# Stacks of three first pairs loaded during earlier batches, 24 early double maxima, identity turned into the empty output bank

## The chip, the cores and the metric

The kernel runs on one core of one Trainium2 chip. The time is in device microseconds (us), as the median of several executions. Five engines work side by side: TensorE (PE, matmuls; its weight loads are PEld), VectorE (DVE), ScalarE (ACT), GpSimd (POOL) and SyncE (SP, which here only issues DMA transfers).

## The reference

For `x` of 8 batches, 1024 tokens and 256 features:

```python
xn = _layernorm(x)
q, k, v = ((xn @ W.T).reshape(B, S, H, Hd) for W in (Wq, Wk, Wv))      # 16 heads of 16
attn = softmax(einsum('bqhd,bkhd->bhqk', q, k) / sqrt(256))
a = einsum('bhqk,bkhd->bqhd', attn, v).reshape(B, S, D)
h = relu(xn @ quantize(W1).T + b1)                                      # 1024 hidden
out = x + a + h @ quantize(W2).T + b2                                   # quantize: -1, 0, 1
```

## The kernel before

**Part A** (`part_a`) goes through the 8 batches, each in two halves `u` of 512 tokens. In a half PE does, for `m` = 0 to 3, two hidden tiles (`hidden`, line 639) and one tile of queries or keys (line 682), then four tiles of values (line 700), transposes of the next half's input (line 622), and four token tiles of the second feed-forward product (line 722). Products are made of a high and a low part of each operand, so ACT writes the high part out of PSUM and DVE the rest: `hl` (line 561) for the hidden tiles, `qk_st` (line 564) for queries and keys. At the head of a half, DVE makes the statistics of the next half's `x` (`variances`, line 459), and these stand in its queue ahead of the half's first `hl`. POOL adds `x` and `b2` into `Y` (line 370). SP stores each tile of queries and keys to the DRAM tensor `qk_parts` (line 324), the values to `v_pairs` (line 328), and then loads the `x` of a later half (line 293). The bodies run first batch, loop over the middle batches, last batch (`looped`).

**Part B** (`part_b`) goes through 64 pairs of heads. A pair's queries and keys lie in two tiles of 128 partitions, `q_stack` and `k_stack`, called its stacks; head `a` = 0 lies in rows 0 to 49, head 1 in rows 64 to 113. Eight transfers load them from `qk_parts` (`load_stacks`, lines 154 and 155), and rows of `k_stack` that have to be 1 come from a POOL memset of the whole tile ahead of the loads. Four tiles of stacks turn in a ring. A pair is 8 steps `t`; in each, PE makes 4 tiles of scores (line 1046), ACT their exponentials (line 931), and PE the products with the values (line 1066, into the one bank `po` = `ps_out`, two steps late: LAG). The softmax needs each query's maximum first. For that PE makes the scores a second time, turned the other way (`max_matmul`, line 176; 32 tiles in a pair), and DVE reduces each (line 983). These maxima run ahead: in steps 0 to 3 of pair j for the second half of pair j+1, in steps 4 to 7 for the first half of pair j+2. At step 4 (`TURN`) DVE joins the 32 columns (line 990), PE turns them into rows (line 1074), and DMAs put them into `q_stack`.

What runs ahead in pairs 0 and 1 has no place in that order. So batch 7, the last of part A, takes **early twos** between its own work: `early_two(n)` on PE makes two of these tiles into two neighbouring banks of part A's PSUM, and `early_maxima(n)` on DVE reduces both in one instruction (line 539). `n` 0 to 15 are pair 0, from 16 on pair 1. A two waits until DVE has taken an earlier one (`max_taken`), and the first until its stacks are there (`stacks_loaded`). There are 20; the other 12 of pair 1 (24 tiles) are made up in steps 0 to 3 of pair 0 (`catch_up`: three twos in a step, where a regular step has two). The stacks of pairs 0 and 1 share memory with the raw feed-forward weights (`wf_raw`), which are dead after the first batch. POOL's memsets of their `k_stack` and SP's 16 loads stand at the head of the last batch's body, on SP ahead of that batch's stores:

```python
if last:
    for m in range(MT):
        sp.wait_ge(qk_stored[m], 64)
    for r in range(EARLY_PAIRS):
        first_stacks(r)
```

The products' bank `po` is zeroed by a DVE memset at the start of part B (line 999), since rows that no product writes are copied and turned with the rest; the first product waits for it (`out_zeroed`).

Of the kernel before, what the change touches and what calls it, by code (L numbers as in the profile page):

```python
# [41 lines left out]
UN = 4  # L42
# [15 lines left out]
EARLY_PAIRS = 2  # L58
EARLY_TWOS = 20
# [59 lines left out]
class Shared:  # L119


    def __init__(self, nc, ctx):
# [4 lines left out]
        with ExitStack() as early:  # L127
            self.wf_raw = [early.enter_context(nc.sbuf_tensor(name, [P, DH * FF], F32))
                           for name in ("w1_raw", "w2_raw")]

# [17 lines left out]
def load_stacks(eng, qk_d, q_stack, k_stack, head, a, done):  # L148

    for qk, st in ((0, q_stack), (1, k_stack)):  # L150
        two = qk_d[qk, bass.ds(head, 1)][0]
        src = two[0].unsqueeze(0).broadcast_to([2, HD, S]) if qk == 0 else two
        row = HALF * a
        eng.dma_start(st[row:row + 2 * HD, :].bitcast(F32), src).then_inc(done, 16)
        eng.dma_start(st[row + 2 * HD:row + QROWS, :].bitcast(F32), two[1 - qk]).then_inc(done, 16)
# [24 lines left out]
def part_a(nc, x, wqkt, wvt, w1t, w2t, b1t, b2, qk_d, v_d, shared):  # L180
    with ExitStack() as ctx:  # L181
# [7 lines left out]
        wqk_raw = sb("wqk_raw", [P, DH, 2 * D])  # L189
# [6 lines left out]
        wf_raw = shared.wf_raw  # L196
        w1q = sb("w1q", [P, DH, FF], F32R)
        wqk = [sb("wqk_hi", [P, DH, 2 * D], F32R), sb("wqk_lo", [P, DH, 2 * D], F32R)]
        mag = sb("mag", [P, 1024])
# [81 lines left out]
        def early_banks(n):  # L281

            if n < 4 or 9 <= n < 15 or n in (17, 19):
                return 6
            return 2 if n < 16 else 4
# [4 lines left out]
        def _(sp):  # L290
# [13 lines left out]
            def first_stacks(r):  # L304

                sp.wait_ge(stacks_set, r + 1)
                for a in range(2):
                    load_stacks(sp, qk_d, qs[r], ks[r], 2 * r + a, a, stacks_loaded[r])

            def body(it, first, last):  # L310
                if last:

                    for m in range(MT):
                        sp.wait_ge(qk_stored[m], 64)
                    for r in range(EARLY_PAIRS):
                        first_stacks(r)
                for u in range(2):
                    for m in range(MT):
# [20 lines left out]
            looped(sp, B, {2 * MT, 2 * TB, 2}, body)  # L339
# [8 lines left out]
        def _(pool):  # L348
# [11 lines left out]
            def body(it, first, last):  # L360
                if last:

                    pool.wait_ge(w_ternary, 2)
                    for r in range(EARLY_PAIRS):
                        constant_rows(r)

                for u in range(2):
# [5 lines left out]
                    op.then_inc(xb_ready, 1)  # L373

# [71 lines left out]
        def _(dve):  # L446
# [87 lines left out]
            def early_maxima(n):  # L534
# [3 lines left out]
                bank = early_banks(n)  # L538
# [12 lines left out]
            def body(it, first, last):  # L551
                for u in range(2):
# [24 lines left out]
                    if last and u == 0:  # L577
                        early_maxima(4)
                        early_maxima(5)
                    if last and u == 1:  # L580
                        early_maxima(TWOS - 1)

                        dve.wait_ge(max_taken, TWOS)
# [5 lines left out]
                    for t2 in range(TB // 2):  # L589
                        if last and u == 0:  # L590
                            for n in ((6,), (7, 8))[t2]:
                                early_maxima(n)
                        if last and u == 1:
                            early_maxima(TWOS + 2 * t2)
                            if t2 == 0:
                                dve.wait_ge(row_hi_ready, 1)
                                nc.vector.scalar_tensor_tensor(mlo[:], ps[0:2 * NT, COLS_BANK, 0:P], -1.0,
                                                               mhi[:].bitcast(F32), ALU.mult,
                                                               ALU.subtract).then_inc(row_lo_ready, 1)
                            else:  # L600
                                early_maxima(TWOS + 3)
# [7 lines left out]
                        if last and u == 1 and t2 == 0:  # L609
                            early_maxima(TWOS + 1)  # L610
# [4 lines left out]
        def _(pe):  # L615
# [42 lines left out]
            def body(it, first, last):  # L658
                for u in range(2):

                    wait(pe, xt_lo_ready, it, 2 * DH, DH * (u + 1))
                    for m in range(MT):
                        for f in range(2 * m, 2 * m + 2):
                            if last and u == 1 and f == 0:
                                pe.wait_ge(max_taken, 9)
# [24 lines left out]
                    for t in range(TB):  # L690
                        if t == 0 and last:

                            pe.wait_ge(max_taken, 15 if u else 4)
# [10 lines left out]
                        if last and u == 0 and t % 2:  # L704
                            early_two(4 + t // 2)
                        if last and u == 1 and t == 1:
                            early_two(TWOS - 1)
# [4 lines left out]
                    for t in range(TB):  # L712
                        if last and u == 1 and t == TB - 1:
                            early_two(EARLY_TWOS - 1)
# [13 lines left out]
                        if last and u == 0 and t < TB - 1:  # L728
                            early_two(6 + t)
                        if last and u == 1:  # L730
# [4 lines left out]
                            if t < TB - 1:  # L735
                                early_two(TWOS + t)

            def early_two(n):

                if n == 0:  # L740
                    pe.wait_ge(stacks_loaded[0], EARLY_LOADS)

                    pe.wait_ge(xt_lo_ready, DH * (2 * B - 1))
                elif n == 4:
                    pe.wait_ge(h_ready, FT * (2 * B - 1) - 2)
                elif n == 9:
                    pe.wait_ge(xt_lo_ready, 2 * DH * B)
                elif n == TWOS - 1:
                    pe.wait_ge(h_ready, 2 * FT * B - 2)
                elif n == TWOS:  # L750
# [429 lines left out]
```

## Time and profile before

| | us |
|---|---|
| median of 3 runs | 1726.96 (1725.95 to 1727.94) |
| profiled execution, its own time | 1723.96 |
| its span | 1722.2 |
| PE / DVE / ACT / POOL busy | 1685.7 / 1517.6 / 1377.9 / 201.9 |
| mean granted PE clock | 0.993 of full |

The span lies inside the profiled execution's own time; 1.76 us are around it. Busy time is the union of an engine's instructions; a busy PE is not PE at its peak, since matmuls overlap. All times inside the span count from its start. Part A ends near 434 us and part B takes the rest.

### The profile page before, as it was taken

The numbers are of one execution on the slowest core, as the hardware profiler recorded it, in microseconds if no ns is written. First come the engines' busy times: TensorE is split into PE (matmuls) and PEld (weight loads), VectorE is DVE, ScalarE is ACT, GpSimd is POOL, SyncE is SP. The second block draws the span as 40 slices with busy tenths as digits, with TensorE's granted clock in tenths as the row PEclk, the third lists the DMA queues.
The fourth block names the chain that finished last, engine by engine and source line by source line (L and its number), as shares of the span: only waits on it lengthen the run. The fifth ranks groups of instructions, "written<-read, shape, count | busy, mean of one in ns | idle before, by whom it ended". The sixth has DMA issues, their size and how long they took to land.

```text
span 1722.2 us, 42709 instructions
## 1 busy us (share of the span) xinstructions
PE 1685.7 (98%) x15044; PEld 922.2 (54%) x15044; DVE 1517.6 (88%) x2770; ACT 1377.9 (80%) x2683; POOL 201.9 (12%) x346
## 2 busy tenths in 40 slices
PE   6999999989999999999999999999999999999998
PEld 5899888877444444444444444444444444444443
DVE  7655666566999999999999999999999999999991
ACT  5655665554688888888898888898888889888897
POOL 2111011100011010101101111101111110111011
PEclk9999999999899999999999999999999999999999
DMA  4344434443211112211212121212221221211110
GB/s 148 118 128 146 130 117 129 141 136 99 71 48 58 46 57 54 67 49 58 57 45 65 56 62 45 57 46 64 56 61 46 58 57 52 68 49 58 46 36 14
DMA packets 79090, 124.67 MB, mean 72 GB/s; under 512 B 11488, under 2 KB 47712, under 8 KB 78944
## 3 DMA queue, kind: packets, MB, share of 16 engines
q1 hardware_dynamic: 76640, 114.21, 22.6%
q0 software_dynamic: 2304, 8.39, 1.6%
q8 instruction: 107, 1.75, 0.4%
q14 instruction: 39, 0.32, 0.1%
HBM read 70.65 MB, written 50.86 MB: 71 GB/s over the span
## 4 chain that ended last, share of the span: by engine, by line
PE 51%; DVE 15%; issue 8%; DVEq 1%; POOL 0%; ACT 0%
PE ps_out L1066 21%; DVE max_halves L983 15%; PE ps_scores L1046 15%; PE ps_maxima L176 12%; PE ps_maxima L1081 2%; DVEq L99 1%; PE ps_maxima L1074 0%; DVE max_cols L990 0%; DVEq L114 0%; POOL out L918 0%; POOL Y L914 0%; POOL o_norm L902 0%; ACT o_t L952 0%; DVE rec L997 0%; ACT turned L945 0%
## 5 line engine op out<-in xcount | busy, mean ns | idle before, releaser
L983 DVE TENSOR_REDUCE max_halves<-ps_maxima 128x1 f32<-128x512 f32 x2008 | 1222.6, 682 | 7.9 <-PE ps_maxima L176 1.0
L931 ACT ACTIVATE probs<-ps_scores 128x512 f32<-128x512 f32 x2048 | 1081.9, 600 | 122.8 <-PE ps_scores L1046 100.3
L1046 PE MATMUL ps_scores<-q_stack,k_stack 50*128 50x512 f32 x2048 | 715.1, 442 | 1.1 <-PEq L181 1.1
L176 PE MATMUL ps_maxima<-k_stack,q_stack 48*128 48x512 f32 x2008 | 677.5, 442 | 1.2 <-DVE max_halves L983 1.1
L1066 PE MATMUL ps_out<-probs,v_tile 128*17 128x344 f32 (+3 forms) x8192 | 592.2, 384 | 0.0
L1046 PEld LDWEIGHTS ps_scores<-q_stack,k_stack 50*128 50x128 f32 x2048 | 326.8, 185 | 236.2 <-ACT probs L931 185.3
L176 PEld LDWEIGHTS ps_maxima<-k_stack,q_stack 48*128 48x128 f32 x2008 | 312.7, 185 | 165.9 <-DVE max_halves L983 157.5
L1066 PEld LDWEIGHTS ps_out<-probs,v_tile 128*17 128x17 f32 x8192 | 163.2, 96 | 261.7 <-issue 229.1
L413 ACT ACTIVATE hf<-psA,b1c 128x512 f32<-128x512 f32 x128 | 88.8, 694 | 140.9 <-PE psA L639 139.6
L894 POOL CAST max_hi<-max_neg 16x128 fp32r<-16x128 f32 x63 | 17.6, 279 | 881.3 <-ACT max_neg L938 881.3
L561 DVE TENSOR_TENSOR hl<-hf,hh 128x512 fp32r<-128x512 f32 x128 | 84.1, 687 | 11.9 <-ACT hh L414 11.9
L606 DVE TENSOR_TENSOR Y<-psA,Y 128x256 f32 (+1 forms) x64 | 24.2, 420 | 78.4 <-PE psA L722 78.4
L414 ACT ACTIVATE hh<-psA,b1c 128x512 fp32r<-128x512 f32 x128 | 88.9, 694 | 0.0
L370 POOL TENSOR_TENSOR Y<-xin,b2b 128x256 f32 (+1 forms) x64 | 48.3, 785 | 319.2 <-DMA xin<-x 309.5
L639 PE MATMUL psA<-xt_hi,w1q 128*128 128x512 f32 x256 | 83.4, 408 | 1.7 <-DVE xt_lo L500 1.7
L639 PE MATMUL psA<-xt_lo,w1q 128*128 128x512 f32 x256 | 82.3, 403 | 0.0
L722 PE MATMUL psA<-w2q,hh 128*128 128x256 f32 x512 | 72.5, 284 | 0.0
L722 PE MATMUL psA<-w2q,hl 128*128 128x256 f32 x512 | 70.6, 280 | 0.0
L902 POOL TENSOR_TENSOR o_norm<-turned,rec 128x256 f32<-128x256 f32 x64 | 39.7, 621 | 237.7 <-DVE rec L997 237.7
L722 PEld LDWEIGHTS psA<-w2q,hh 128*128 128x128 f32 x512 | 64.7, 188 | 1.6 <-issue 1.6
L722 PEld LDWEIGHTS psA<-w2q,hl 128*128 128x128 f32 x512 | 64.6, 188 | 0.0
L639 PEld LDWEIGHTS psA<-xt_lo,w1q 128*128 128x128 f32 x256 | 49.4, 193 | 12.3
(84 smaller groups left out, 1008.8 us busy)
## 6 DMA issues: line engine op xcount, KB each, us to landing
qk_parts<-qk_st SPq DMA_DIRECT2D x128, 256.0 KB
q_stack<-qk_parts SPq DMA_DIRECT2D x128, 128.0 KB
k_stack<-qk_parts SPq DMA_DIRECT2D x128, 128.0 KB
v_pairs<-v_st SPq DMA_DIRECT2D x16, 544.0 KB, 6.8
v_tile<-v_pairs SPq DMA_DIRECT2D x64, 136.0 KB
xin<-x SPq DMA_DIRECT2D x16, 512.0 KB, 7.2
q_stack<-qk_parts SPq DMA_DIRECT2D x128, 64.0 KB
k_stack<-qk_parts SPq DMA_DIRECT2D x128, 64.0 KB
```

What stands on the lines that cost most here:

```text
L176: return nc.tensor.matmul(bank, q_stack[rows, qt * P:(qt + 1) * P], k_stack[rows, kh * BANK:(kh + 1) * BANK], start=True, stop=True)
L370: op = nc.gpsimd.tensor_tensor(y_tile(it, u, t), xin[:, u, t, :].rearrange("p (h c) -> p h c", h=DH), b2b[:].rearrange("p (h c) -> p h c", ...
L413: nc.scalar.activation(hf[:, f % 4, :], bank, ACT.Relu, bias=b1c[:, f:f + 1])
L414: nc.scalar.activation(hh[:, f, :], bank, ACT.Relu, bias=b1c[:, f:f + 1]).then_inc(h_ready, 1)
L561: nc.vector.tensor_tensor(hl[:, f, :], hf[:, f % 4, :], hh[:, f, :].bitcast(F32), ALU.subtract).then_inc(hl_ready, 1)
L639: mm = nc.tensor.matmul(ps[:, (f + 2) % 4, :], w1q[:, h, f * P:(f + 1) * P], xt[part][:, h, :], start=(n == 0), stop=(n == 3))
L722: mm = nc.tensor.matmul(ps[:, t // 2, t % 2 * D:(t % 2 + 1) * D], hid[:, f, t * P:(t + 1) * P], w2q[:, f, :], start=(n == 0), stop=(n == 2 ...
L902: nc.gpsimd.tensor_tensor(on[:], turned[:, :, 0:HD], rec[:].unsqueeze(2).broadcast_to([P, 2 * NT, HD]), ALU.mult).then_inc(o_normed, 1)
L931: nc.scalar.activation(pr[:, t % NP, s, :], sc[:, score_bank(it, j, 4 * t + s), :], ACT.Exp, scale=1.0 / D ** 0.5).then_inc(probs_ready, 1)
L983: nc.vector.tensor_reduce(mpart[:, j % 2, s:s + 1], mx[:, max_bank(j, n), :], AX_X, ALU.max).then_inc(maxima_taken, 1)
L1046: nc.tensor.matmul(sc[:, score_bank(it, j, s), :], ks[r][rows, kt * P:(kt + 1) * P], qs[r][rows, qh * BANK:(qh + 1) * BANK], start=True, s ...
L1066: mm = nc.tensor.matmul(po[32 * g:32 * g + VC, cols], vt[:, r, t, a * VC:(a + 1) * VC], pr[:, t % NP, 2 * qh + a, cols], start=(t == 0 and ...
```

## The change

Three pairs are early instead of two, and 24 twos instead of 20. Each pair's eight stack loads are spread over one batch (batches 2, 3 and 4), one after each tile's stores; SP's loop is written out for that. POOL's memsets of three `k_stack` move into the first batch's body, where they wait for the two feed-forward weight matrices to be reduced to -1, 0, 1 (`w_ternary`) and the projection weights to be split (`w_split`). The raw projection weights `wqk_raw` and the scratch `mag` join the memory that stacks share. Places and banks of the twos are set by new tables: in the first half of batch 7 the first two moves from after `m` = 1 to inside `m` = 2, and the second product gets up to two twos after a token tile; the second half has 14 twos instead of 11. In part B, `catch_up` goes: steps 0 to 3 of pair 0 have the regular four tiles of maxima. The memset of `po` and `out_zeroed` go too; in steps 0 and 1 of pair 0, where no products exist yet, PE turns the identity into `po`, three times four 128x128 transposes.

```diff
-EARLY_PAIRS = 2
-EARLY_TWOS = 20
+EARLY_PAIRS = 3
+EARLY_TWOS = 24
...
-        EARLY_HIDDEN = {(0, 2): 1, (0, 3): 3, (1, 0): 9, (1, 1): 11, (1, 2): 13}
-        EARLY_QK = {(0, 1): 0, (0, 2): 2, (1, 0): 10, (1, 1): 12, (1, 2): 14}
...
+        EARLY_HIDDEN = {(0, 2): 0, (0, 3): 1, (1, 0): 10, (1, 1): 12, (1, 2): 14, (1, 3): 16}
+        EARLY_QK = {(1, 0): 11, (1, 1): 13, (1, 2): 15}
+        EARLY_BANKS = (6, 6, 2, 2, 4, 2, 4, 2, 4, 2) + (6,) * 7 + (2, 4, 6, 4, 6, 4, 6)
...
-            def first_stacks(r):
-
-                sp.wait_ge(stacks_set, r + 1)
-                for a in range(2):
-                    load_stacks(sp, qk_d, qs[r], ks[r], 2 * r + a, a, stacks_loaded[r])
+            def first_stack(r, u, m):
+
+                if u == 0 and m == 0:
+                    sp.wait_ge(stacks_set, r + 1)
+                    for n in range(MT):
+                        sp.wait_ge(qk_stored[n], 64)
+                a, n = (MT * u + m) // 4, (MT * u + m) % 4
+                dst, src = stack_loads(qk_d, qs[r], ks[r], 2 * r + a, a)[n]
+                sp.dma_start(dst, src).then_inc(stacks_loaded[r], 16)
...
+                        if 2 <= it < 2 + EARLY_PAIRS:
+                            first_stack(it - 2, u, m)
...
-            looped(sp, B, {2 * MT, 2 * TB, 2}, body)
+            for it in range(B):
+                body(it, it == 0, it == B - 1)
...
+                if first:
+
+                    pool.wait_ge(w_split, 1)
+                    pool.wait_ge(w_ternary, 2)
+                    for r in range(EARLY_PAIRS):
+                        constant_rows(r)
...
-                        if last and u == 0 and t < TB - 1:
-                            early_two(6 + t)
+                        if last and u == 0:
+                            for n in ((4, 5), (6, 7), (8,), ())[t]:
+                                early_two(n)
...
-                            if t < TB - 1:
-                                early_two(TWOS + t)
+                            for n in ((2, 3), (4, 5), (6,), ())[t]:
+                                early_two(TWOS + n)
...
+                else:
+                    pe.wait_ge(max_taken, max(k for k in range(n) if EARLY_BANKS[k] == EARLY_BANKS[n]) + 1)
...
-            nc.vector.memset(po[:], 0.0).then_inc(out_zeroed, 1)
...
-                        if first and j == 0 and t < LEAD:
-                            for i in catch_up(t):
-                                maxima(it, 1, i)
-                        elif maxing:
+                        if maxing:
...
+            def fill_out():
+
+                for n in range(4):
+                    nc.tensor.transpose(po[:, n * P:(n + 1) * P], ident[:], ident[:])
...
+                            else:
+                                fill_out()
```

Three places show how instructions move. The first is SP's queue. Before, from the last `x` load of the looped batches on (the second half of the stack loads and batch 7's first stores and its values; the loads of pair 0 stand just ahead, alike):

```order
L154 DMA q_stack1<-qk_parts 32x1x1024
L155 DMA q_stack1<-qk_parts 16x1024
L154 DMA k_stack1<-qk_parts 32x1024
L155 DMA k_stack1<-qk_parts 16x1024
L324 DMA qk_parts<-qk_st 8x16x512 x8
L328 DMA v_pairs<-v_st 128x8x136
L324 DMA qk_parts<-qk_st 8x16x512 x8
L328 DMA v_pairs<-v_st 128x8x136
```

Now, in the first half of batch 2, with the `x` load of the half before it at the top:

```order
L296 DMA xin<-x 128x4x256
L325 DMA qk_parts<-qk_st 8x16x512 x2
L315 DMA q_stack0<-qk_parts 32x1x1024
L325 DMA qk_parts<-qk_st 8x16x512 x2
L315 DMA q_stack0<-qk_parts 16x1024
L325 DMA qk_parts<-qk_st 8x16x512 x2
L315 DMA k_stack0<-qk_parts 32x1024
L325 DMA qk_parts<-qk_st 8x16x512 x2
L315 DMA k_stack0<-qk_parts 16x1024
L331 DMA v_pairs<-v_st 128x8x136
L296 DMA xin<-x 128x4x256
```

Sixteen loads in a row have become one between two tiles' stores, in six halves; the last of a half stands ahead of its values' store and its `x` load.

The second place is POOL. Before, at the end of the loop over batches 1 to 6 and in batch 7:

```order
L370 TENSOR_TENSOR Y<-xin,b2b 128x2x128
L114 REGISTER_ALU
L114 COMPARE_AND_BRANCH
L358 MEMSET k_stack0 128x1024
L358 MEMSET k_stack1 128x1024
L370 TENSOR_TENSOR Y<-xin,b2b 128x2x128 x8
```

Now, from the first batch's eight additions on:

```order
L368 TENSOR_TENSOR Y<-xin,b2b 128x2x128 x8
L362 MEMSET k_stack0 128x1024
L362 MEMSET k_stack1 128x1024
L362 MEMSET k_stack2 128x1024
L114 UNCONDITIONAL_BRANCH
```

The memsets have gone from ahead of batch 7's additions to behind batch 0's.

The third place is PE at the start of part B, steps 0 and 1 of pair 0 and the first tiles of step 2. Before:

```order
L1046 MATMUL ps_scores<-q_stack0,k_stack0 128x512
L176 MATMUL ps_maxima<-k_stack1,q_stack1 128x512 x2
L1046 MATMUL ps_scores<-q_stack0,k_stack0 128x512 x2
L176 MATMUL ps_maxima<-k_stack1,q_stack1 128x512 x2
L1046 MATMUL ps_scores<-q_stack0,k_stack0 128x512 x2
L176 MATMUL ps_maxima<-k_stack1,q_stack1 128x512 x2
L1046 MATMUL ps_scores<-q_stack0,k_stack0 128x512 x2
L176 MATMUL ps_maxima<-k_stack1,q_stack1 128x512 x2
L1046 MATMUL ps_scores<-q_stack0,k_stack0 128x512
L176 MATMUL ps_maxima<-k_stack1,q_stack1 128x512 x4
L1046 MATMUL ps_scores<-q_stack0,k_stack0 128x512
```

Now, over the same two steps:

```order
L1028 MATMUL ps_scores<-q_stack0,k_stack0 128x512 x2
L186 MATMUL ps_maxima<-k_stack1,q_stack1 128x512
L1055 MATMUL ps_out<-ident 128x128 x4
L186 MATMUL ps_maxima<-k_stack1,q_stack1 128x512
L1028 MATMUL ps_scores<-q_stack0,k_stack0 128x512 x2
L186 MATMUL ps_maxima<-k_stack1,q_stack1 128x512 x2
L1028 MATMUL ps_scores<-q_stack0,k_stack0 128x512
L1055 MATMUL ps_out<-ident 128x128 x4
L1028 MATMUL ps_scores<-q_stack0,k_stack0 128x512
L186 MATMUL ps_maxima<-k_stack1,q_stack1 128x512 x2
L1028 MATMUL ps_scores<-q_stack0,k_stack0 128x512
L1055 MATMUL ps_out<-ident 128x128 x4
```

Twelve tiles of maxima have become eight, and three groups of four transposes stand between them.

## Rows read from the trace of the kernel before

**Rows 1.** The page: TensorE's granted clock in 40 slices; the costliest group

```profile
PEclk9999999999899999999999999999999999999999
...
L983 DVE TENSOR_REDUCE max_halves<-ps_maxima 128x1 f32<-128x512 f32 x2008 | 1222.6, 682 | 7.9 <-PE ps_maxima L176 1.0
```

**Rows 2.** Timeline of PE: heads of batches 6 and 7, and batch 7's first two

```profile
315.22 0.64 PE L639 MATMUL psA<-xt_hi,w1q 128*128 128x512 f32 x2
...
364.92 0.64 PE L639 MATMUL psA<-xt_hi,w1q 128*128 128x512 f32 x2
...
376.72 0.79 PE L176 MATMUL psA<-k_stack,q_stack 48*128 48x512 f32 x2 [5.08 <-DMA k_stack<-qk_parts]
```

**Rows 3.** Stretches of batch 7: length, busy PE PEld DVE ACT POOL, PEclk, DMA, GB/s

```profile
375.00:376.00 1.00, 0.00 (x0) 0.00 (x0) 0.85 (x5) 1.00 (x3) 0.00 (x0) 0.60 0.14 49
...
381.00:382.00 1.00, 1.00 (x4) 0.41 (x3) 0.55 (x2) 0.74 (x2) 0.00 (x0) 0.50 0.47 150
382.00:383.00 1.00, 1.00 (x5) 0.82 (x6) 1.00 (x1) 0.53 (x1) 0.00 (x0) 0.99 0.52 195
```

**Rows 4.** Timeline of SP's queue and of DVE at batch 7's head

```profile
362.22 0.76 SPq L154 DMA_DIRECT2D q_stack<-qk_parts  x1
...
370.37 0.42 SPq L155 DMA_DIRECT2D k_stack<-qk_parts  x1
...
369.73 1.41 DVE L459 BATCH_NORM_STATS2 stats<-xin 128x6 f32<-128x256 f32 x4 [3.75 <-DMA xin<-x]
```

**Rows 5.** Timelines of POOL, DVE and PE around the two memsets, in batch 6

```profile
319.40 1.84 POOL L358 MEMSET k_stack<- 128x1024 f32 x2
...
318.90 2.38 DVE L470 TENSOR_SCALAR diff<-diff 128x4 f32<-128x4 f32 x1
...
327.56 0.74 PE L682 MATMUL psA<-xt_hi,wqk_hi 128*128 128x512 f32 x2 [0.46 <-DVE qk_st L564]
```

**Rows 6.** Timelines of POOL, DVE and PE in the first batch

```profile
13.03 8.53 POOL L370 TENSOR_TENSOR Y<-xin,b2b 128x256 f32<-128x256 f32 x8 [9.70 <-DMA b2b<-b]
...
14.48 1.63 DVE L528 SCALAR_TENSOR_TENSOR w1q<-w_raw,thresh,mag 128x1024 fp32r<-128x1024 f32 x1
...
34.92 1.29 DVE L528 SCALAR_TENSOR_TENSOR w2q<-w_raw,thresh,mag 128x1024 fp32r<-128x1024 f32 x1
36.12 1.29 DVE L561 TENSOR_TENSOR hl<-hf,hh 128x512 fp32r<-128x512 f32 x2
...
38.06 0.50 PE L700 MATMUL psA<-wv_hi,xt_hi 128*128 128x256 f32 x2 [2.33 <-DVE qk_st L564]
```

**Rows 7.** Timeline of PE: the last product of part A and its twos

```profile
428.75 0.49 PE L176 MATMUL psA<-k_stack,q_stack 48*128 48x512 f32 x2
429.17 1.20 PE L722 MATMUL psA<-w2q,hh 128*128 128x256 f32 x8
...
431.25 0.73 PE L176 MATMUL psA<-k_stack,q_stack 48*128 48x512 f32 x4
431.91 1.21 PE L722 MATMUL psA<-w2q,hh 128*128 128x256 f32 x8
432.96 1.10 PE L722 MATMUL psA<-w2q,hl 128*128 128x256 f32 x8
435.18 0.47 PE L1046 MATMUL ps_scores<-q_stack,k_stack 50*128 50x512 f32 x1 [1.12 <-PEq L181]
```

**Rows 8.** Timeline of DVE: maxima and joins of part B's first pairs

```profile
435.72 9.06 DVE L983 TENSOR_REDUCE max_halves<-ps_maxima 128x1 f32<-128x512 f32 x15
...
451.42 0.19 DVE L990 TENSOR_REDUCE max_cols<-max_halves 128x16 f32<-128x32 f32 x1
...
471.21 0.19 DVE L990 TENSOR_REDUCE max_cols<-max_halves 128x16 f32<-128x32 f32 x1
```

**Rows 9.** Stretches of 1 us at the start of part B, columns as in rows 3

```profile
436.00:437.00 1.00, 1.00 (x6) 0.36 (x3) 1.00 (x3) 1.00 (x3) 0.98 (x2) 0.82 0.67 173
...
446.00:447.00 1.00, 1.00 (x18) 0.51 (x16) 1.00 (x2) 0.89 (x2) 0.00 (x0) 0.56 0.67 184
```

More of the change, by code:

```diff
@@ L129, in __init__ @@
                            for name in ("w1_raw", "w2_raw")]
+            self.wqk_raw = early.enter_context(nc.sbuf_tensor("wqk_raw", [P, DH, 2 * D], F32))
+            self.mag = early.enter_context(nc.sbuf_tensor("mag", [P, 1024], F32))
         self.qs, self.ks = [], []
@@ L145, in __init__, with stack_loads @@
         self.rows_placed = [ctx.enter_context(nc.semaphore(f"rows_placed{n}")) for n in range(2)]
-def load_stacks(eng, qk_d, q_stack, k_stack, head, a, done):
+def stack_loads(qk_d, q_stack, k_stack, head, a):
+    loads = []
     for qk, st in ((0, q_stack), (1, k_stack)):
@@ L153, in load_stacks @@
         row = HALF * a
-        eng.dma_start(st[row:row + 2 * HD, :].bitcast(F32), src).then_inc(done, 16)
-        eng.dma_start(st[row + 2 * HD:row + QROWS, :].bitcast(F32), two[1 - qk]).then_inc(done, 16)
+        loads.append((st[row:row + 2 * HD, :].bitcast(F32), src))
+        loads.append((st[row + 2 * HD:row + QROWS, :].bitcast(F32), two[1 - qk]))
+    return loads
+def load_stacks(eng, qk_d, q_stack, k_stack, head, a, done):
+    for dst, src in stack_loads(qk_d, q_stack, k_stack, head, a):
+        eng.dma_start(dst, src).then_inc(done, 16)
 def place_rows(eng, q_stack, mhi, mlo, done):
@@ L360, in body @@
             def body(it, first, last):
[L361 to L365, printed above, removed]
                 for u in range(2):
@@ L589, in body @@
                     for t2 in range(TB // 2):
-                        if last and u == 0:
-                            for n in ((6,), (7, 8))[t2]:
+                        if last:
+                            for n in (((4, 5), (8, 9)), ((TWOS + 2,), (TWOS + 6, TWOS + 7)))[u][t2]:
                                 early_maxima(n)
[L593 to L601, printed above, removed]
+                        if last and u == 1 and t2 == 0:
+                            dve.wait_ge(row_hi_ready, 1)
+                            nc.vector.scalar_tensor_tensor(mlo[:], ps[0:2 * NT, COLS_BANK, 0:P], -1.0,
+                                                           mhi[:].bitcast(F32), ALU.mult,
+                                                           ALU.subtract).then_inc(row_lo_ready, 1)
+                            early_maxima(TWOS + 3)
                         wait(dve, y_mm, it, TB, TB // 2 * u + t2 + 1)
@@ L608, in body @@
                         op.then_inc(y_ready, 1)
-                        if last and u == 1 and t2 == 0:
-                            early_maxima(TWOS + 1)
+                        if last and t2 == 0:
+                            for n in ((6, 7), (TWOS + 4, TWOS + 5))[u]:
+                                early_maxima(n)
             looped(dve, B, {16, 2 * LN, 2, 2 * DH, 2 * FT, 2 * MT, TB}, body)
@@ L704, in body @@
                         if last and u == 0 and t % 2:
-                            early_two(4 + t // 2)
+                            early_two(2 + t // 2)
                         if last and u == 1 and t == 1:
-                            early_two(TWOS - 1)
+                            early_two(TWOS + 1)
                     if not (last and u == 1):
@@ L712, in body @@
                     for t in range(TB):
-                        if last and u == 1 and t == TB - 1:
-                            early_two(EARLY_TWOS - 1)
+                        if last and t == TB - 1:
+                            early_two(EARLY_TWOS - 1 if u else 9)
                         if t % 2 == 0:
@@ L840, in part_b @@
         TURN = STEPS - LEAD
-        def catch_up(t):
-            return range(AHEAD + 3 * t, AHEAD + 3 * t + 3)
         block = ctx.enter_context(nc.Block())
@@ L858, in _ @@
             for r in range(EARLY_PAIRS):
-                load_v(r, r)
-            for r in range(EARLY_PAIRS, UN - 1):
-                sp.wait_ge(stacks_set, r - EARLY_PAIRS + 1)
-                for a in range(2):
-                    load_stacks(sp, qk_d, qs[r], ks[r], 2 * r + a, a, loaded[r])
                 load_v(r, r)
@@ L1096, in maxima_of @@
             def maxima_of(j, t, first, last):
-                if first and j == 0 and t < LEAD:
-                    return [(1, n) for i in catch_up(t) for n in (2 * i, 2 * i + 1)]
                 ahead, g = lead(t)
```

55 lines of the change are left out of this document (17 added, 38 removed).

## The prediction

> **What bounds the kernel now.** I read the page first. Its clock row has one digit under 9 in forty [rows 1], so what the change can win is local. Cut into short stretches, the trace shows PE busy nearly throughout part A and DVE in all of part B, with exceptions just where the edits are.
>
> First, the head of batch 7. PE stands still 5.08 us in front of the first early two, and the row names the landing of `k_stack` as what ended it [rows 2]. The clock falls meanwhile: the stretch 375 to 376 has 0.60, which is 0.2 us at full and 0.8 at half, so it fell at about 375.2, which is 3.56 us after PE stopped at 371.64, and it is back at 382.0 [rows 3]. From 376.72 to 382.0 PE worked at half speed. SP issued 16 loads from 362.22 to 370.8, and behind them DVE's statistics waited 3.75 us for their `x` [rows 4].
>
> Second, the first four steps of part B. Between pair joins, pair 0 to pair 1 takes 19.79 us [rows 8], so a regular half pair is 9.9 us. PE starts part B at 435.18 [rows 7] and the first join is at 451.42, 16.2 us later [rows 8]. Two things fill the difference: DVE has 24 reductions there instead of 16, at 0.604 us (15 in 9.06) [rows 8], and the clock is low from 436.6 (mean 0.82) to 446.9 (mean 0.56) [rows 9]. Note what PE had done when the clock fell: it had been idle 1.12 us at the change of parts [rows 7] and had then run 1.4 us of half-array tiles.
>
> DVE's 2008 reductions had 7.9 us of idle time before them in all [rows 1], and pairs follow each other at one pace. What is won or lost ahead of 451.42 moves the end by as much.
>
> **The change, part by part.**
>
> *Stack loads in batches 2 to 4.* They have landed three batches before the first two, whose wait for them goes: **-5.08**. The half clock behind it lasted 376.72 to 382.0, and half of 5.28 us is **-2.65**. The next thing late there would be `x`, whose 3.75 us came behind the same 16 loads; with those gone nothing new stands there. In batches 2 to 4 one load more stands behind each tile's stores on SP. An issue takes 0.4 to 0.8 us [rows 4] and SP waits for DVE between tiles: 0, hidden by PE's work on the next tile. It costs if `x` comes late by more than DVE's slack. DVE was held 2.2 us in batch 6 and PE lost 0.46 of it [rows 5], so about 1.75 us are free. The written-out SP loop has the same transfers: 0.
>
> *Memsets.* The two in batch 6 took 1.84 us, to 321.24, and DVE's operation on four elements a partition at 318.90 took 2.38, to 321.28; it stood still for nearly all of that, and PE's 0.46 us pause at 327.56 waited for DVE behind it [rows 5]: **-0.46**. The three now run in batch 0, once `w_ternary` is done, at 36.21 (34.92 + 1.29) [rows 6]. There PE already waits 2.33 us for DVE's two `hl` and one `qk_st` [rows 6], so what delays those delays PE one for one. The bounds: 0, if `hl` isn't hindered; or the second `hl` is held as that small operation was, until the third memset ends, 36.21 + 3 x 0.92 = 38.97, though it would start at about 36.77: +2.2. Then PE would be idle 2.33 + 2.2 = 4.5 us, longer than the 3.56 after which the clock fell in batch 7, and the low clock would cost 2.65 again: +4.85 in all. I take the row of an operation of `hl`'s own kind, with two inputs in SBUF, beside a busy POOL: line 528 takes 1.63 us during POOL's additions and 1.29 without [rows 6]. Twice 0.35 is **+0.7**; PE is then idle 3.0 us, and the clock holds. The memset of 1 tile less in part B meets only reductions from PSUM: 0.
>
> The Trainium skill (SBUF — State Buffer, section "SBUF: two separate sides") says that a VectorE operation with two SBUF inputs contends only with a GpSimd operation that reads SBUF, and one in a two-port mode with any. That agrees with the 2.38 us of the one-input operation at 318.90 [rows 5] and the 1.63 beside additions [rows 6], and a memset reads nothing: by it this term is 0 and the sum 0.7 lower.
>
> *Four more twos.* Batch 6 takes 315.22 to 364.92, 49.70 us, or 49.24 without its pause; batch 7 takes 364.92 to about 434.06 (432.96 + 1.10), 69.14 [rows 2, 7]. Of the 19.9 us more, 7.73 are the wait and its clock. The other 12.2 over 20 twos make 0.61 each: **+2.4** for four, with whatever waits for DVE they have. The low bound: a second two right behind a first adds 0.24 (0.66 against 0.42) [rows 7], so +1.0. The high bound: each waits out a double reduction, 2 x 0.604 [rows 8], so +4.8. The waits I expect are before the last token tile of each half, where DVE must take two twos and also add into `Y`.
>
> *Start of part B.* With 16 reductions and full clock, four steps take 9.9 us from 435.18: join at 445.1, **-6.3**. The memset of `po` lies ahead of DVE's first reduction and gives at most tenths; the twelve transposes fill the place of the missing products, so I count steps 0 and 1 as regular ones. But the idle time at the change of parts stays, and the clock can fall as before. If it stays low as long (10.24 us), PE has done 1.46 + 5.12 = 6.6 us of its 9.9 by 446.9 and joins at 450.2: -1.2. Between them I go by batch 7, where dense work brought the clock back 5.3 us after the restart [rows 2, 3], since full-array transposes now stand in steps 0 and 1: 1.46 + 2.65 = 4.1 us done by 441.9, join at 447.7, **-3.7**.
>
> Sum: -5.08 - 2.65 - 0.46 + 0.7 + 2.4 - 3.7 = **-8.8**. The profiled execution's 1723.96 us becomes 1715.2; the median of the runs lies 3.0 above it, so 1718.2. All bounds low: -5.08 - 2.65 - 0.46 + 0 + 1.0 - 6.3 = -13.5, 1713.5. All high: -8.19 + 4.85 + 4.8 - 1.2 = +0.3, 1727.3.
>
> **The rivals.**
>
> *The clock holds at the start of part B* (-6.3 there): -11.4, 1715.6. For it: PE has less to wait for, with DVE's share cut by a third. Against: the fall came 1.4 us after the restart, when step 0 was the same [rows 7, 9].
>
> *The transposes don't bring it back* (-1.2 there): -6.3, 1720.7. For it: before, the clock stayed low over 10 us though PE was busy in every slice of it, until products came [rows 9]; so not every work raises it. Against: transposes use the whole array, which scores and maxima (48 and 50 rows) don't. The Trainium skill (TensorE: Matmul & The Clock Gate, section "Part 4: PE-mode transpose") says that transposes don't count as PE being busy in the same way and don't bring full clock; no row here shows transposes by themselves.
>
> *Memsets hold `hl`* (+4.85 instead of +0.7): -4.6, 1722.4. For it: one small operation was held through two memsets in a row [rows 5]. Against: that had one input, `hl` has two. Together with the rival before it: -2.1, 1724.9, no measurable change.
>
> *`x` comes late in six halves*, the other side. In batch 7 it was 3.75 us late for DVE behind 16 loads [rows 4]. If the extra loads make it 4.5 us late in each half of batches 2 to 4, PE loses 4.5 - 1.75 = 2.75 six times, 16.5 us: +7.7, 1734.7, slower. From (8.8 + 3.45) / 6 + 1.75 = 3.8 us each this decides. Against: behind the last stores of a half now stands one load of 64 KB, not sixteen.
>
> **How the numbers follow.** 0.2% is 3.45 us, about what a measurement of this kernel can tell from no change, so faster means below 1723.5. Chances: the forecast 0.35, clock holds 0.22, transposes don't count 0.13, memsets hold `hl` 0.18, both of those 0.07, late `x` 0.05. The first three lie below 1723.5 but for 0.02 of the third, and of the fourth, 1.1 us from the line, I put 0.10 below: faster 0.78. Between the lines are the other 0.08 of it, the 0.02, and the 0.07: same 0.17. Slower 0.05. The range 1713.0 to 1725.5 goes from all bounds low to the two joined rivals, and leaves out late `x` and the tails of the twos.
>
> **What would show it.** Right: no wait for DMA before the first two and clock 1.00 through batch 7; batch 7 about 64 us long; memsets near 36 us with PE's pause there under 3.3 us; part B's first join 10 to 13 us after PE's start. Wrong: `hl` at 36 us held till 39, with the clock falling at 40; low clock in part B up to the first products; DVE waiting for `x` in batches 2 to 4; or new waits of PE for `max_halves` in the second product of batch 7 that cost more than 1.2 us a two.

## The result, and the profile after

| | before | after |
|---|---|---|
| median | 1726.96 us (1725.95 to 1727.94) | 1718.14 us (1717.56 to 1718.95) |
| profiled execution, its own time | 1723.96 | 1718.95 |
| its span | 1722.2 | 1717.2 |

The ratio is 0.9949, with a 95% interval of 0.9934 to 0.9963: 8.8 us faster, against 8.8 predicted. The two profiled executions lie only 5.0 apart, and that difference is the first hint that the sum came out right for partly wrong reasons.

The page after, its clock row and the group that answers to that of [rows 1]. No slice is under 9 now, and DVE's idle time ahead of its reductions is the same 7.9 us:

```profile
PEclk9999999999999999999999999999999999999999
...
L970 DVE TENSOR_REDUCE max_halves<-ps_maxima 128x1 f32<-128x512 f32 x2000 | 1217.0, 679 | 7.9 <-PE ps_maxima L186 0.9
```

PE's timeline after, in batch 0, in batches 3 and 4, in batch 7 and at the start of part B:

```profile
37.48 0.50 PE L702 MATMUL psA<-wv_hi,xt_hi 128*128 128x256 f32 x2 [2.82 <-DVE qk_st L568]
...
38.37 1.91 PE L624 MATMUL psA<-ident,xn 128*128 128x128 f32 x8
...
186.93 1.03 PE L624 MATMUL psA<-ident,xn 128*128 128x128 f32 x8
...
208.08 0.73 PE L684 MATMUL psA<-xt_hi,wqk_hi 128*128 128x512 f32 x2 [0.66 <-DVE qk_st L568]
...
212.49 1.03 PE L624 MATMUL psA<-ident,xn 128*128 128x128 f32 x8
...
379.24 0.50 PE L186 MATMUL psA<-k_stack,q_stack 48*128 48x512 f32 x2
383.64 0.50 PE L186 MATMUL psA<-k_stack,q_stack 48*128 48x512 f32 x2 [0.43 <-DVE max_halves L543]
386.57 0.51 PE L702 MATMUL psA<-wv_hi,xt_hi 128*128 128x256 f32 x2 [0.82 <-DVE max_halves L543]
...
436.59 0.47 PE L1028 MATMUL ps_scores<-q_stack,k_stack 50*128 50x512 f32 x1 [1.12 <-PEq L191]
...
437.48 0.66 PE L1055 MATMUL ps_out<-ident 128*128 128x128 f32 x4
```

The first two at 379.24 waits for nothing; before, it waited 5.08 us [rows 2]. In place of that wait stand two small ones for DVE, 0.43 and 0.82 us. The transposes, one group in a half, are the milestones of part A: from 186.93 to 212.49 a half of the stack loads takes 25.56 us.

DVE's and POOL's timelines after: `hl` beside the memsets, the statistics of a half in batch 3, and the joins of [rows 8]:

```profile
35.54 1.28 DVE L565 TENSOR_TENSOR hl<-hf,hh 128x512 fp32r<-128x512 f32 x2
35.75 2.73 POOL L362 MEMSET k_stack<- 128x1024 f32 x3 [14.06 <-DVE w2q L532]
...
198.78 1.41 DVE L463 BATCH_NORM_STATS2 stats<-xin 128x6 f32<-128x256 f32 x4 [2.19 <-DMA xin<-x]
...
437.13 9.66 DVE L970 TENSOR_REDUCE max_halves<-ps_maxima 128x1 f32<-128x512 f32 x16 [0.87 <-PE ps_maxima L186]
446.82 0.18 DVE L977 TENSOR_REDUCE max_cols<-max_halves 128x16 f32<-128x32 f32 x1
466.62 0.19 DVE L977 TENSOR_REDUCE max_cols<-max_halves 128x16 f32<-128x32 f32 x1
```

Two `hl` took 1.28 us beside the memsets. The statistics waited 2.19 us for `x`, where before the halves of batches 3 to 5 had waits of 0.27 to 0.53. The first join is 10.23 us after PE's first score (446.82 - 436.59), against 16.24 [rows 7, 8], and the second follows 19.80 later, as before.

Stretches after at the start of part B, columns as in [rows 3]. Where [rows 9] had 0.82 and 0.56, the clock stays at 1.00, its level of 2.4 GHz:

```profile
437.00:438.00 1.00, 1.00 (x10) 0.54 (x6) 0.87 (x2) 0.91 (x2) 0.50 (x1) 1.00 0.33 101
438.00:440.00 2.00, 2.00 (x14) 1.39 (x14) 2.00 (x4) 2.00 (x5) 0.00 (x0) 1.00 0.65 190
440.00:446.00 6.00, 6.00 (x58) 2.65 (x58) 6.00 (x11) 5.52 (x11) 0.00 (x0) 1.00 0.43 129
```

The difference of the two profiled executions, cut at the milestones, beside the prediction's terms:

| stretch | before | after | difference | predicted |
|---|---|---|---|---|
| batch 0, transposes to transposes | 24.36 | 25.88 | +1.5, less 0.5 for an earlier start | +0.7 |
| ten halves behind it (63.24 to 306.84; 64.25 to 313.39) | 243.60 | 249.14 | +5.5 | 0 |
| batch 6, transposes to transposes | 49.69 | 48.87 | -0.8 | -0.5 |
| batch 7, to the end of its last product | 69.14 | 64.74 | -4.4 | -5.3 |
| first score to first join | 16.24 | 10.23 | -6.0 | -3.7 |

They add up to 4.7 of the 5.0 us between the two executions.

### The profile page after: what moved, and what is told of

It reads as the page before. It is cut to its first block, busy times and chain, and to the rows that moved or that the text cites. A ratio compares the mean times of both kernels' runs of the same rounds, so it can differ in the third digit from the quotient of the medians.

```text
span 1717.2 us, 42404 instructions
## 1 busy us (share of the span) xinstructions
PE 1682.5 (98%) x15056; PEld 920.3 (54%) x15056; DVE 1512.2 (88%) x2765; ACT 1376.1 (80%) x2683; POOL 202.2 (12%) x346
## 3 DMA queue, kind: packets, MB, share of 16 engines
q8 instruction: 107, 1.75, 0.4%
## 4 chain that ended last, share of the span: by engine, by line
PE 71%; DVE 2%; issue 1%; POOL 0%; DVEq 0%; ACT 0%
PE ps_out L1047 30%; PE ps_scores L1028 21%; PE ps_maxima L186 16%; PE ps_maxima L1067 2%; DVE max_halves L970 2%; PE ps_maxima L1060 1%; DVEq L99 0%; POOL out L905 0%; POOL Y L901 0%; POOL o_norm L889 0%; ACT o_t L939 0%; DVE max_cols L977 0%; ACT turned L932 0%; DVE rec L984 0%
```

## The experiments

Before was run again beside each set: medians 1726.24 (22 runs, 1722.96 to 1729.36; experiments 1 to 4), 1726.34 (23 runs; 5 to 8) and 1726.14 (9 runs; 9). Ratios are to these, with their 95% intervals. The theories at the start: full-array transposes hold the clock at the start of part B (rival: the shorter DVE chain alone does it); and the halves of batches 2 to 4 are long because the loads stand ahead of `x` in SP's queue (rival: the loads' traffic, wherever they stand).

**1. The change without the transposes.** `po` is zeroed by DVE's memset again:

```diff
+            nc.vector.memset(po[:], 0.0).then_inc(out_zeroed, 1)
...
+                        pe.wait_ge(out_zeroed, 1)
...
-                            else:
-                                fill_out()
```

> The changed kernel without the twelve transposes of the identity; the bank is zeroed by the DVE memset as before. In the changed kernel the clock held through the start of part B and the first join came 10.23 us after PE's first score (446.82 - 436.59). Theory 1, the dense transposes hold the clock there: without them it falls as before, to half within some 2 us of PE's restart, the first join comes 12.5 to 15 us after it, and the median is 2 to 5 us longer, 1720 to 1723. Theory 2, fewer tiles of maxima are enough (PE waits less for DVE): the clock holds, the first join stays at 10 to 10.7 us, and the time at 1718.1 within 0.7.

Measured: 1720.46 us (1719.75 to 1721.45), ratio 0.9964 [0.9952, 0.9977], 2.3 above the change. Its stretches:

```profile
437.00:438.00 1.00, 1.00 (x6) 0.42 (x5) 1.00 (x3) 1.00 (x3) 0.00 (x0) 1.00 0.21 62
438.00:440.00 2.00, 2.00 (x8) 1.24 (x8) 2.00 (x4) 1.88 (x5) 0.00 (x0) 0.68 0.57 163
440.00:444.00 4.00, 4.00 (x28) 1.49 (x30) 3.51 (x7) 2.49 (x5) 0.00 (x0) 0.50 0.46 132
444.00:446.00 2.00, 2.00 (x24) 0.64 (x12) 0.99 (x2) 0.75 (x3) 0.00 (x0) 0.61 0.12 49
```

Its first score, first reductions and first join:

```profile
434.83 0.47 PE L1031 MATMUL ps_scores<-q_stack,k_stack 50*128 50x512 f32 x1 [1.12 <-PEq L191]
435.37 6.67 DVE L971 TENSOR_REDUCE max_halves<-ps_maxima 128x1 f32<-128x512 f32 x11
446.75 0.19 DVE L978 TENSOR_REDUCE max_cols<-max_halves 128x16 f32<-128x32 f32 x1
```

PE is busy in all of these stretches with and without the transposes, DVE's first reduction comes 0.54 us after the first score in both, and still the clock falls to its half level only without them. First score to first join: 11.92 us, against 10.23. The clock stays at 1.00 there in all four traces that have the transposes and 16 reductions (the change and runs 2, 5 and 8), and falls to 0.50 in every trace without the transposes. So the transposes hold the clock. The Trainium skill (TensorE: Matmul & The Clock Gate, section "Part 4: PE-mode transpose") says that transposes don't count as a busy PE in the same way and that full clock doesn't engage for them. Here the measurement decides otherwise: 1.00 with them, 0.50 without. The clock was at 1.00 when they began, so they are shown to keep it, among other tiles; that they would bring it back from 0.50 is not shown.

**2. The change with a half's four loads behind its `x` load.**

```diff
-                        if 2 <= it < 2 + EARLY_PAIRS:
-                            first_stack(it - 2, u, m)
...
                         load_x(at(it) + 1, u)
+                    if 2 <= it < 2 + EARLY_PAIRS:
+                        for m in range(MT):
+                            first_stack(it - 2, u, m)
```

> The changed kernel with the four stack loads of a half issued behind the half's load of x, not one after each tile's stores. In the changed kernel the halves of batches 2 to 4 take 25.0 to 25.6 us instead of 24.4, 4.9 us in all, and DVE's statistics wait 1.8 to 2.4 us for x. Theory 1, the order in SP's queue makes x late (its issue came 4.9 us after the half's transposes instead of 2.4): these halves go back to 24.4, and the time falls by 4 to 5 us, to 1713.1 to 1714.2. Theory 2, the loads' traffic makes x late wherever they stand in the half: the halves stay near 25.5, now with x or the next stores late, and the time stays at 1718 within 1.

Measured: 1719.56 us (1718.47 to 1722.4), ratio 0.9962 [0.9948, 0.9975]: no better than the change. SP's queue and DVE in one half:

```profile
189.34 1.79 SPq L296 DMA_DIRECT2D xin<-x  x1
191.31 1.38 SPq L315 DMA_DIRECT2D q_stack<-qk_parts  x2
192.73 0.88 SPq L315 DMA_DIRECT2D k_stack<-qk_parts  x2
...
198.77 1.41 DVE L464 BATCH_NORM_STATS2 stats<-xin 128x6 f32<-128x256 f32 x4 [3.21 <-DMA xin<-x]
```

`x` is issued 3.4 us behind the transposes of this half (185.90) now, 1.5 sooner than in the same half of the change (4.9, below), but DVE waits 3.21 us for it, longer than the 2.19 there. The DMA view between 150 and 300 us shows why, first of the change, then of this kernel (number of issues, size, median us to landing):

```profile
xin<-x SPq DMA_DIRECT2D x6, 512.0 KB, 7.0
```

```profile
xin<-x SPq DMA_DIRECT2D x6, 512.0 KB, 8.4
```

Behind it, the four loads travel beside `x`, which lands 1.4 us later after its issue. In the change its flight is as long as before (7.0 there too), and its issue comes late: at 191.87, 4.9 us behind the transposes of 186.93. My theory of the order in the queue and its rival each hold for one of the two kernels. What they share is `x` at the end of its half, with no time to spare.

**3. The kernel before, again,** for the offset between its profile and its median.

> The kernel before, a second time, for a second trace: its profiled execution took 1723.96 us and the median of its runs 1726.96, so 3.0 us lie somewhere. Theory 1, the clock at the start of part B or behind the wait of 5.08 us is low for longer in most executions: a trace near 1727 shows 5 to 7 us more at half clock than the first, and everything else alike. Theory 2, transfers of x land later in most executions: the halves of part A take longer, with waits for x of over 1 us each, and the clock as in the first trace.

Measured: median 1726.17 (1723.84 to 1728.69, 10 runs), profiled execution 1728.69. In this one the clock fell in batch 0 behind a pause of 2.94 us (2.33 in [rows 6]), the first two waited 5.92 us, and in part B the half clock lasted from about 440.7 beyond the first join at 455.31:

```profile
440.00:442.00 2.00, 2.00 (x9) 1.25 (x8) 2.00 (x4) 2.00 (x5) 0.41 (x1) 0.68 0.58 166
442.00:455.00 13.00, 13.00 (x62) 5.56 (x59) 11.50 (x20) 5.49 (x11) 0.00 (x0) 0.50 0.42 116
455.00:457.00 2.00, 2.00 (x10) 0.90 (x14) 1.68 (x5) 1.25 (x3) 0.00 (x0) 0.50 0.12 49
```

Up to the second join this execution is 4.8 us behind the first profile: 1.3 in batch 0 and 1.4 in part B, where the clock differs, 1.4 at the end of part A, where the wait for `k_stack` is 0.8 longer, and 0.7 in the ten halves. So somewhat over half of it lies where the change works.

**4. The kernel before with the transposes alone** in place of the memset of `po` (the first edit, reversed, on before).

> The kernel before with one part of the change alone: the identity is turned into the empty bank in steps 0 and 1 of pair 0, in place of the memset; 24 tiles of maxima stay in the first four steps. Theory 1, the transposes hold the clock: no stretch under 0.9 from 436 on, DVE reduces without a gap and the first join comes 15 us after PE's first score instead of 16.2; the time is 1 to 3 us shorter than before. Theory 2, they do nothing for the clock: it is low from 436.6 to 446.9 as before, PE has 1.3 us of work more at full clock or 2.5 at half, and the time is the same or up to 2.5 us longer.

Measured: 1725.87 us (1722.55 to 1728.75), ratio 0.9998 [0.9989, 1.0007]. Nothing, although the clock falls later (0.70 in 444 to 446) and comes back by 450. DVE's 24 reductions set this stretch: they are 9.06, 1.89 and 3.68 us of work with 0.55 idle, to the join at 452.96, 15.76 us after the first score.

```profile
437.74 9.06 DVE L982 TENSOR_REDUCE max_halves<-ps_maxima 128x1 f32<-128x512 f32 x15 [0.87 <-PE ps_maxima L176]
447.02 1.89 DVE L982 TENSOR_REDUCE max_halves<-ps_maxima 128x1 f32<-128x512 f32 x3 [0.22 <-PE ps_maxima L176]
449.24 3.68 DVE L982 TENSOR_REDUCE max_halves<-ps_maxima 128x1 f32<-128x512 f32 x6 [0.33 <-PE ps_maxima L176]
```

The transposes pay only once DVE has 16 (run 1 against the change).

**5. The change with `x` loaded early,** behind the second tile's stores and stack load of a half instead of at its end:

```diff
                         if 2 <= it < 2 + EARLY_PAIRS:
                             first_stack(it - 2, u, m)
+                        if m == 1 and not last:
+                            wait_all(sp, (xn_ready, it, 2, u + 1), (xb_ready, it, 2, u + 1))
+                            load_x(at(it) + 1, u)
...
-                    if not last:
-                        wait_all(sp, (xn_ready, it, 2, u + 1), (xb_ready, it, 2, u + 1))
-                        load_x(at(it) + 1, u)
```

> The changed kernel with the load of the next x issued after the second m's stores and stack load of a half, instead of at the half's end. Theory 1 (the stack loads cost time only because the x load, last in its half, lands about 2 us later, and VectorE's statistics, hidden layer and TensorE follow): the halves of batches 2 to 4 come back from 25.0 to 25.6 us to about 24.4, the statistics wait for nothing there, and the time falls by the excess of five halves, 4.9 us, to about 1713.5 (1712 to 1715). Theory 2 (the loads' own traffic delays the stores, and TensorE waits for a q/k buffer wherever the x load stands): the halves stay above 25 us, 1717 to 1719.

Measured: **1712.57 us** (1712.46 to 1713.89), ratio 0.9922 [0.9909, 0.9935], the best version of all, with run 8. The half that had taken 25.56 us takes 24.43 (186.43 to 210.86), and the statistics wait for nothing:

```profile
186.43 1.03 PE L624 MATMUL psA<-ident,xn 128*128 128x128 f32 x8
...
210.86 1.04 PE L624 MATMUL psA<-ident,xn 128*128 128x128 f32 x8
```

```profile
171.52 1.41 DVE L463 BATCH_NORM_STATS2 stats<-xin 128x6 f32<-128x256 f32 x4
196.01 1.39 DVE L463 BATCH_NORM_STATS2 stats<-xin 128x6 f32<-128x256 f32 x4
```

The loads and their traffic are all still there. So late `x` was the whole cost: 4.8 us in the ten halves, and 1.2 more in batch 7.

**6. The kernel before with the stack loads alone.** Eight loads of each of its two pairs go behind the stores of batches 2 and 3, and the memsets behind batch 0; the old order of maxima stays.

```diff
-                if last:
-                    for m in range(MT):
-                        sp.wait_ge(qk_stored[m], 64)
-                    for r in range(EARLY_PAIRS):
-                        first_stacks(r)
...
+                        if 2 <= it < 2 + EARLY_PAIRS:
+                            first_stack(it - 2, u, m)
```

> The kernel before with one part of the change alone: the eight stack loads of each of its two early pairs behind the stores of batches 2 and 3, and the memsets behind batch 0. Twenty early maxima, the catch-up and the memset of the output bank stay. By the prediction's terms: no wait of 5.08 us ahead of the first two, no half clock behind it (2.65), no pause in batch 6 (0.46): minus 8.2. Theory 1 and 2 both charge four halves of batches 2 and 3 with about 1 us each, plus 3.9: about 1722 (1720.5 to 1723.5), and the start of part B stays as before (join about 16 us after the first score). If the loads were free, about 1718.

Measured: 1723.97 us (1721.46 to 1728.31), ratio 0.9986 [0.9977, 0.9994], 2.4 under before and 0.5 above the expected range. The wait for `k_stack` is gone, but a new one stands at the next two:

```profile
379.14 0.50 PE L184 MATMUL psA<-k_stack,q_stack 48*128 48x512 f32 x2 [2.59 <-DVE max_halves L547]
```

```profile
374.77 1.38 DVE L501 TENSOR_SCALAR xn<-xin,mean,rstd 128x256 f32<-128x256 f32 x4
376.06 1.29 DVE L569 TENSOR_TENSOR hl<-hf,hh 128x512 fp32r<-128x512 f32 x2
377.27 0.69 DVE L572 TENSOR_TENSOR qk_st<-psA,qk_st 128x512 fp32r<-128x512 f32 x1
377.87 1.22 DVE L547 TENSOR_REDUCE max_halves<-psA 128x2 f32<-128x1024 f32 x1
```

The two that PE makes at 373.99 is reduced only at 377.87, behind the normalization, two `hl` and one `qk_st` in DVE's queue. In the change the first two comes a tile later, at 379.24, and its reduction holds PE for 0.43 us.

**7. The kernel before with `x` loaded early** (the edit of 5), meant as a control.

> The kernel before with only the x load moved to behind the second m's stores: the control of the run with the changed kernel. Before, the statistics waited 0.3 to 0.5 us for x and TensorE for nothing there, so both theories expect no change: 1725 to 1727.5, halves of 24.36 us. If it gains as much as it does on the changed kernel, the gain there has nothing to do with the stack loads.

Measured: 1723.24 us (1720.51 to 1726.63), ratio 0.9984 [0.9976, 0.9993]. The expectation was wrong by 3 us, and the control is none: in batch 6 the sixteen stack loads stand behind the last `x` load, so SP begins them at 357.95 instead of 362.22 [rows 4], and the first two waits less than the 5.08 us of [rows 2]:

```profile
374.00 0.79 PE L176 MATMUL psA<-k_stack,q_stack 48*128 48x512 f32 x2 [2.84 <-DMA k_stack<-qk_parts]
```

The halves of batches 1 to 5 did stay as they were, 24.43 us, as in run 3.

**8. Run 5 with the three memsets behind batch 1** (`if isinstance(it, int) and it == 1` for `if first`, with POOL's loop written out for it).

> The changed kernel with the x load early as in the first of these runs, and the three memsets of k_stack behind batch 1 instead of batch 0. If the memsets of batch 0 cost nothing (hl took 1.28 us beside them), the time is that of the first of these runs, about 1713.5, and TensorE's pause near 37.5 us and the clock behind it vary as they do without memsets there (2.3 to 2.9 us). If the memsets lengthen that pause, it is 2.3 us, the clock holds at 1.00 from 40 to 60 us, and the time is 1.4 us lower, about 1712.

Measured: 1712.8 us (1712.47 to 1712.94), ratio 0.9922 [0.9909, 0.9935], as run 5. PE's pause in batch 0 is 2.99 us without any memset near it, and the clock falls behind it. The memsets cost nothing in either place.

**9. The kernel before with the loads of 6 and the early `x`.**

> The kernel before with the eight stack loads of its two early pairs behind the stores of batches 2 and 3 and the x load early: all transfers as in the fastest run so far (1712.57), but the order of the maxima, the catch-up and the output bank's memset as before. If the order of the maxima is worth what the traces show in part B (30.03 us from the first score to the second join, against 35.6 to 39.7 without it), this one stands 6 to 10 us above 1712.57: 1719 to 1722, with TensorE still waiting about 2.6 us for VectorE at the second early maximum of batch 7, as in the run with the loads alone. If that wait came from x being late, it is gone here, batch 7 is 2 to 3 us shorter and the time 1717 to 1719. If the loads and x are all the gain and the order of the maxima is worth nothing: 1713 to 1714.

Measured: 1719.53 us (1718.68 to 1721.32), ratio 0.9966 [0.9952, 0.9979], 7.0 above run 5: the new order of the maxima, with its third early pair, and the transposes are worth that much. The wait of run 6 stands between the two cases of the expectation, 1.24 us instead of 2.59, so about half of it came from late `x`:

```profile
376.19 0.50 PE L184 MATMUL psA<-k_stack,q_stack 48*128 48x512 f32 x2 [1.24 <-DVE max_halves L547]
```

Late `x` works here without any wait of DVE for it. In run 6 its landing releases POOL's additions just beside DVE's statistics, and two small operations of these take 0.76 and 0.77 us, the first of them here:

```profile
368.50 2.83 POOL L373 TENSOR_TENSOR Y<-xin,b2b 128x256 f32<-128x256 f32 x4 [21.59 <-DMA xin<-x]
369.89 0.76 DVE L471 TENSOR_TENSOR diff<-stats 128x4 f32<-128x4 f32 x1
```

In run 9 the additions start at 359.30, well ahead of the statistics, and the same two take 0.17 and 0.16: 1.2 of the 1.35 us.

All traces side by side, worked out from their rows (us; batch 7 here from the last transposes ahead of it to part B's first score, so some 9.5 longer than above; joins counted from that score):

| kernel | PE's pause in batch 0 | batch 0 | ten halves | batch 7 | first join | second join |
|---|---|---|---|---|---|---|
| before | 2.33 | 24.36 | 243.60 | 78.65 | 16.24 | 36.03 |
| 3: before again | 2.94 | 25.67 | 244.33 | 80.03 | 16.70 | 37.38 |
| 4: before, transposes | 2.60 | 25.98 | 244.33 | 78.78 | 15.76 | 35.56 |
| 6: loads alone | 2.49 | 25.90 | 245.85 | 75.39 | 16.70 | 39.71 |
| 7: before, early `x` | 2.33 | 24.44 | 244.33 | 75.72 | 16.70 | 37.99 |
| 9: loads, early `x` | 2.64 | 25.93 | 244.26 | 72.52 | 16.13 | 35.92 |
| after | 2.82 | 25.88 | 249.14 | 74.33 | 10.23 | 30.03 |
| 1: no transposes | 2.35 | 24.36 | 249.37 | 73.95 | 11.92 | 31.80 |
| 2: loads behind `x` | 2.33 | 24.43 | 250.96 | 73.74 | 10.24 | 30.03 |
| 5: early `x` | 2.80 | 25.99 | 244.34 | 73.16 | 10.23 | 30.03 |
| 8: memsets in batch 1 | 2.99 | 25.63 | 243.60 | 73.12 | 10.24 | 30.04 |

## Why the prediction was right, and where it was only lucky

The direction and the places of the gains were right; the size agreed because errors cancelled, and that was luck. On the profiled executions I forecast 1715.2 and got 1718.95.

- **The wait and its clock (-5.08, -2.65): right.** No wait at the first two, clock 1.00 through batch 7. With the four twos batch 7 gave 4.4 instead of 5.3; run 5 has 1.2 more there, so what was missing is late `x` again.
- **Four more twos (+2.4): too high.** Run 5 has 24 twos and a batch 7 of 73.16, run 9 has 20 and 72.52, of which 1.24 is a wait that run 5 doesn't have: 0.6 for the four as they stand, 1.9 without that wait. The places of the other twos differ too, so this is no clean price of the four.
- **Start of part B (-3.7): mis-sized; it was -6.0.** The step that failed is "the clock can fall as before" at the change of parts. PE is idle for the same 1.12 us there, but with transposes in steps 0 and 1 the clock never falls. That is the rival with -6.3. Up to the second join the change gains 6.0 us on before; run 1 has 4.2 of it without the transposes, they add 1.8, and by themselves, with DVE's 24 reductions, they gain 0.5 (run 4). The prediction had both causes, but its three cases differed by the clock alone; most of the gain, 4.2, comes with the shorter DVE chain even where the clock falls.
- **Stack loads in batches 2 to 4 (0): wrong; +4.8.** The step that failed is "0, hidden by PE's work on the next tile", with 1.75 us of DVE's slack free. I took the slack from a single stall in batch 6 and asked how long an issue takes, not what it delays. The transfer behind the loads in the queue was `x`, which already reached DVE with no time to spare (waits of 0.27 to 0.53 before). A wait of 2.19 lengthened the half by 1.13 (25.56 against 24.43), so about 1.1 us were free, not 1.75. The rival of late `x` was right in its mechanism and too large in its price: 4.5 us late was assumed, 2.2 came. In the ten halves the other 0.7 of the 5.5 is 0.07 a half, which run 3, the kernel before itself, shows too. The row of batch 7 that warned of this was misread as well. The prediction has that `x` behind the sixteen loads; before, it was issued ahead of them, in the row below, and DVE's statistics got it at 369.73 [rows 4], some 9.4 us later. In the change, with no stack loads behind it, the same `x` takes 7.1 (365.44 to 372.56). So the loads are the likely cause of that wait too, but from behind, as in run 2.

```profile
360.27 1.60 SPq L293 DMA_DIRECT2D xin<-x  x1
```

- **Memsets in batch 0 (+0.7): wrong in kind; 0.** `hl` took 1.28 us beside them, and run 8 has the same time without them. The Trainium skill (SBUF — State Buffer, section "SBUF: two separate sides") lets a VectorE operation with two SBUF inputs contend only with a GpSimd operation that reads SBUF, and a memset reads none; the trace agrees with it. I preferred a row of another kind of POOL work, additions, which do read. The +1.0 that batch 0 shows is the clock behind a pause of 2.82 us, and that comes and goes with the execution (2.33 and 2.94 in the two traces of before). So the step "PE is then idle 3.0 us, and the clock holds" failed too: the pause was no longer than that, and the clock fell. The pause of batch 6 (-0.46) is gone as forecast; that batch is 0.8 shorter.
- **The offset to the median (+3.0): wrong; -0.8.** I added before's distance between profile and median to the changed kernel, as if it belonged to the machine. Most of it is a loss of the kernel before: the wait for `k_stack` and the time at low clock vary. Run 3 had 4.7 us more than the first profile, all of it ahead of the second join. After the change five runs lie within 1.4 us; 22 runs of before span 6.4 (standard deviations 0.5 and 1.8).

The large errors, +4.8 for `x` and -2.3 in part B, with the small ones left the forecast 3.75 too low on the profile, and the wrong offset of 3.0 instead of -0.8 took 3.8 back. At the head of part B of the best version DVE is now busy nearly throughout: 16 reductions in 9.66 us of the 10.23.

## What to carry to other kernels

Before a transfer is put into a queue "between other work", look at the last transfer of each round in that queue and at how long its consumer already waits for it; here a load that could go some 9 us sooner (182.05 in run 5, 191.87 in the change) stood last, and moving it forward took 5.6 us off the change's median and 4.4 off that of the loads alone. An edit can be worth nothing alone and something beside another (the transposes without the shorter DVE chain: 0.4, no clear difference; with it: 2.3), so cost it against the bound that is left when the other is in. And profile a kernel twice before its distance from the median is carried over: what varies from execution to execution may be just what the change removes.

## What the hardware showed that was not expected

- Full-array transposes of the identity kept the granted clock at 1.00 where 48- and 50-row tiles, with PE as busy, let it fall to 0.50 (run 1 against the change).
- Batch 0's clock stayed at 1.00 behind PE pauses of 2.33 to 2.35 us (four traces) and fell behind those of 2.49 to 2.99 (seven), where I had expected it to hold behind 3.0. The fall costs 1.2 to 1.6 us (24.4 against 25.6 to 26.0).
- SP's time for the smaller of `k_stack`'s loads was 0.42 us in the block of sixteen [rows 4] and 0.87 in the change, at 189.74, where it stood between stores; each adds to the delay of what follows in the queue:

```profile
186.54 1.01 SPq L315 DMA_DIRECT2D k_stack<-qk_parts  x1
187.60 2.09 SPq L325 DMA_DIRECT2D qk_parts<-qk_st  x2
189.74 0.87 SPq L315 DMA_DIRECT2D k_stack<-qk_parts  x1
190.65 1.11 SPq L331 DMA_DIRECT2D v_pairs<-v_st  x1
191.87 1.18 SPq L296 DMA_DIRECT2D xin<-x  x1
```
